# Message passing on a graph: the first 12 gathers of a step run at the end of the one ahead of it

### Which function is being tuned?

```python
for _ in range(3):
    m_in = concatenate([h[src], h[dst], edge_attr], axis=-1)
    m = mlp(m_in, msg_w1, ...)               # three layers, relu between them
    agg = segment_sum(m, dst, num_segments=n)
    h = layernorm(h + mlp(concatenate([h, agg], -1), upd_w1, ...), ln_g, ln_b)
return x + h
```

### Which lines change?

The last thing in a step is now the twelve gathers of the next step's first three chunks (in the last step too, where a further pass could use them). They read a new table `early_table`, which holds a row of zeros and two copies of the rows of the first 23 blocks; its rows are stored block by block beside those of `src_table`, and an edge whose source lies in the last two blocks takes the row of zeros. Those rows are added at the start of the next step by six bfloat16 matmuls per chunk: three parts of each of the two blocks times one-hots of the 1,536 edges' source nodes, made once in step 0. The parts are made by VectorE at the end of a step. The setup loads the first indices edge by edge, writes the row of zeros, and fills one of the two copies with zeros (`LOW` is 23 x 128 = 2944 rows, 1.5 MB). In the loads of a chunk, the edge features now go ahead of the target indices.

```diff
+        early_table = nc.dram_tensor("early_table", [1 + 2 * LOW, P], F32).ap()
...
+                    sp.dma_start(head_rows[:, :], src_pt[:, 0:EARLY * TPC].rearrange("p t -> t p")).then_inc(head_in, 16)
+                sp.dma_start(early_table[0:1, :], x_nm[P - 1:P, FULL, :]).then_inc(stored, 16)
+                sp.dma_start(early_table[1:1 + LOW, :].rearrange("(q p) f -> p q f", p=P // 2),
+                             x_nm[P // 2:P, FULL, :].unsqueeze(1).to_broadcast([P // 2, 2 * TAIL, P])).then_inc(stored, 16)
...
-                sp.wait_ge(stored, 48)
+                sp.wait_ge(head_ready, 1)
+                sp.dma_start(head_short, head_rows_s[:, :]).then_inc(stored, 16)
+                sp.wait_ge(stored, 96)
...
                 def split_features_weights():
                     dve.wait_ge(loaded, 16 * WEIGHT_LOADS)
+                    dve.wait_ge(head_in, 16)
+                    dve.tensor_copy(head_rows_s[:, :], head_rows[:, :]).then_inc(head_ready, 1)
...
+                        def early_indices():
+                            at = early_off[:, 0:1] if s == 1 else float((old if last_step else new) * LOW)
+                            dve.scalar_tensor_tensor(out=early_idx[:, :], in0=head_low[:, :], scalar=at, in1=head_row[:, :],
+                                                     op0=ALU.mult, op1=ALU.add).then_inc(early_ready, 1)
+                        def tail_onehot():
+                            link = Chain(dve, tail_setup)
+                            link(dve.tensor_copy(head_row[:, :], src_sb[:, 0:EARLY * TPC]))
+                            link(dve.tensor_scalar(head_low[:, :], head_row[:, :], float(LOW), None, ALU.is_lt))
+                            link(dve.scalar_tensor_tensor(out=head_row[:, :], in0=head_row[:, :], scalar=1.0, in1=head_low[:, :],
+                                                          op0=ALU.add, op1=ALU.mult))
+                            early_indices()
+                            dve.wait_ge(head_spread, 16)
+                            for b in range(2):
+                                link(dve.tensor_scalar(tail_node[:, b:b + 1], part_iota[:, :], float(LOW + b * P), None, ALU.add))
+                                dve.tensor_scalar(tail_onehots[b], head_bc, tail_node[:, b:b + 1], None, ALU.is_equal)
...
+                        def tail_parts_of():
+                            link = Chain(dve, tail_split)
+                            to, left = tail_parts[new], dst_left[:, :, :]
+                            dve.wait_ge(src_rows_out, TAIL + 1)
+                            dve.wait_ge(third_parts, TAIL + 1)
+                            link(dve.tensor_copy(to[:, :, 0, :], src_rows[:, :, :]))
+                            link(dve.tensor_tensor(left, src_rows[:, :, :], to[:, :, 0, :], ALU.subtract))
+                            link(dve.tensor_copy(to[:, :, 1, :], left))
+                            dve.tensor_tensor(to[:, :, 2, :], left, to[:, :, 1, :], ALU.subtract)
...
-                        with pool.Fori(0, ITERS) as i:
+                        for k in range(early, SLOTS):
+                            gather(0, k, src_old, idx)
+                        with pool.Fori(0, ITERS - 1) as i:
                             for k in range(SLOTS):
...
+                                gather(i + 1, k, src_old, idx)
+                        pool.wait_ge(early_ready, 1)
+                        if not last_step:
+                            pool.wait_ge(early_stored, 16 * TAIL)
+                        for k in range(EARLY):
+                            gather(ITERS, k, early_table, early_idx)
+                        for k in range(EARLY):
+                            for j in range(k * TPC, (k + 1) * TPC):
+                                pool.wait_ge(gathered[j], 16 * (ITERS + (k >= early)))
...
                             sp.wait_ge(src_rows_out, n + 1)
+                            if nb == 1:
+                                sp.dma_start(early_table[bass.ds(b * P + (1 + new * LOW), P), :], src_rows[:, 0, :]).then_inc(early_stored, 16)
...
                             pe.wait_ge(relu1_done, c + 1)
+                            begun = k < early and isinstance(i, int) and i == 0
+                            if begun and k == 0:
+                                tail_rows(0)
+                                tail_rows(1)
+                            elif begun and k >= 2:
+                                tail_rows(k)
                             pe.wait_ge(edge_in_in[k], 16 * (i + 1))
...
+                        def tail_rows(k):
+                            pe.wait_ge(relu1_done, k + 1)
+                            for b in range(2):
+                                for part in range(3):
+                                    pe.matmul(z[k % 2][:, :], tail_parts[old][:, b, part, :],
+                                              tail_onehots[b][:, k * CHUNK:(k + 1) * CHUNK],
+                                              start=(b == 0 and part == 0), stop=False)
```

More of the change, by code:

```diff
@@ L41 @@
 LAG = 3
+EARLY = 3
 EPS = 1e-5
@@ L64, in gnn_program @@
     STEPS = 3
+    TAIL = BLOCKS - 2
+    LOW = TAIL * P
     PAIRS = CWIN // 2
@@ L90, in gnn_program @@
         dst_short = nc.dram_tensor("dst_short", [CHUNKS, CHUNK], I16).ap()
+        early_table = nc.dram_tensor("early_table", [1 + 2 * LOW, P], F32).ap()
+        head_short = nc.dram_tensor("head_short", [EARLY * TPC, P], I16).ap()
         bank_all = ctx.enter_context(nc.psum_tensor("bank", [P, 8, CHUNK], F32))
@@ L173, in gnn_program @@
         dst_rows_s = sb("dst_rows_s", [CHUNKS, CHUNK], I16)
+        head_rows = sb("head_rows", [EARLY * TPC, P], I32)
+        head_rows_s = sb("head_rows_s", [EARLY * TPC, P], I16)
+        head_low = sb("head_low", [P, EARLY * TPC])
+        head_row = sb("head_row", [P, EARLY * TPC])
+        early_idx = sb("early_idx", [P, EARLY * TPC], I32)
+        early_off = sb("early_off", [P, 1])
+        tail_node = sb("tail_node", [P, 2])
         x_nm = sb("x_nm", [P, BLOCKS, P])
@@ L211, in gnn_program @@
         count_bufs = [counts_bf[:, 0, :], counts_bf[:, 1, :], third_buffer]
+        prep_bf = prep[:, :, :].rearrange("p v t -> p (v t)").bitcast(BF16)
+        spare_bf = wide[:, COLS:].bitcast(BF16)
+        HEAD = EARLY * CHUNK
+        tail_onehots = [prep_bf[:, 0:HEAD], spare_bf[:, 0:HEAD]]
+        tail_parts = [prep_bf[:, HEAD + v * 6 * P:HEAD + (v + 1) * 6 * P].rearrange("p (b s f) -> p b s f", b=2, s=3)
+                      for v in range(2)]
+        head_bc = part_left[:, :, :].rearrange("p s n -> p (s n)").bitcast(I16)[:, 0:HEAD]
         key_onehot = wide[:, :].bitcast(BF16)[:, 0:2 * TPC * KEYS].rearrange(
@@ L365, in gnn_program @@
         block_used = sem("block_used")
+        head_in = sem("head_in")
+        head_ready = sem("head_ready")
+        head_spread = sem("head_spread")
+        tail_setup = sem("tail_setup")
+        tail_split = sem("tail_split")
+        early_stored = sem("early_stored")
+        early_ready = sem("early_ready")
         gathered = [sem(f"gathered{j}") for j in range(SLOTS * TPC)]
@@ L368, in gnn_program @@
                     idx_ready, onehot_ready, onehot_t_ready, seg_done, window_added, gathers_begun, z_done, relu1_done, y_done,
-                    relu2_done, keys_ready, counts_cleared, counted, degrees_counted, degrees_added, sums_copied, squared, hidden1_summed, relued, hidden1_done, hidden2_done, updated, biased, sums_read, product1_done, product2_done, product3_done, sampled, measured, rooted, inverted, shifted, normalised, rows_ready, turned, columns_ready, products_ready, src_rows_out, first_parts, left_ready, second_parts, third_parts, gained, kept, windows_ready, based, stats_begun, evacuated, scaled, columns_done, spread, weighted_ready, rows_scaled, columns_rooted, degrees_picked, spread_rooted, columns_inverted, feat_in, feat_split, split_begun, feat_stored, *block_ready, block_used, *dst_bc_in, *dst_win_in, *edge_in_in, *gathered]
+                    relu2_done, keys_ready, counts_cleared, counted, degrees_counted, degrees_added, sums_copied, squared, hidden1_summed, relued, hidden1_done, hidden2_done, updated, biased, sums_read, product1_done, product2_done, product3_done, sampled, measured, rooted, inverted, shifted, normalised, rows_ready, turned, columns_ready, products_ready, src_rows_out, first_parts, left_ready, second_parts, third_parts, gained, kept, windows_ready, based, stats_begun, evacuated, scaled, columns_done, spread, weighted_ready, rows_scaled, columns_rooted, degrees_picked, spread_rooted, columns_inverted, feat_in, feat_split, split_begun, feat_stored, *block_ready, block_used, head_in, head_ready, head_spread, tail_setup, tail_split, early_stored, early_ready, *dst_bc_in, *dst_win_in, *edge_in_in, *gathered]
         nums = sorted(s.num for s in all_sems)
@@ L582, in _ @@
                     sp.dma_start(to, frm).then_inc(loaded, 16)
```

(52 more changed lines are left out.)

### What does the profiler show before the change?

One profiled execution on the slowest core, in us unless ns is written; L12 is line 12 of the kernel. 1 busy time (PEld: TensorE's weight loads), 2 busy tenths in 40 slices (PEclk: granted clock), 3 DMA queues, 4 the chain that ended last, 5 costly groups with the idle time before them and its releaser, 6 DMA issues. The chain is left out here.

```text
span 2327.2 us, 45208 instructions
## 1 busy us (share of the span) xinstructions
PE 1864.8 (80%) x11073; PEld 1408.3 (61%) x11073; DVE 1171.6 (50%) x3551; ACT 731.6 (31%) x1391; POOL 1399.0 (60%) x1436
## 2 busy tenths in 40 slices
PE   3665679999958888888886898888885888888986
PEld 3333334444436777666664676767773677777765
DVE  7999976535243444444442344444443344444443
ACT  6667644434341222222221122222221111111111
POOL 1333334433037777777755777777774777777774
PEclk8889889999968888888885878898787777777777
DMA  2000034442034555555534545545552444555442
GB/s 61 0 0 0 0 82 110 118 119 66 1 113 125 125 133 130 128 132 127 126 88 112 127 124 131 135 127 126 129 133 78 123 119 124 127 127 128 123 125 69
DMA packets 231861, 236.79 MB, mean 102 GB/s; under 512 B 77378, under 2 KB 198668, under 8 KB 231796
## 3 DMA queue, kind: packets, MB, share of 16 engines
q1 hardware_dynamic: 191860, 154.12, 24.9%
q0 software_dynamic: 39936, 81.87, 15.4%
HBM read 201.32 MB, written 34.51 MB: 101 GB/s over the span
## 5 line engine op out<-in xcount | busy, mean ns | idle before, releaser
L1690 POOL DMA_INDIRECT shared<-src_table,idx x1248 | 1187.0, 951 | 442.7 <-issue 379.9
L1739 ACT ACTIVATE shared<-bank,b_col 128x512 f32<-128x512 f32 x312 | 214.3, 687 | 877.1 <-PE bank L1834 873.9
L1834 PE MATMUL bank<-ident,shared 128*128 128x128 f32 x1248 | 286.8, 324 | 202.9 <-DMA shared<-src_table,idx 201.5
L1843 PE MATMUL bank<-w,shared 128*128 128x128 f32 x2496 | 429.8, 328 | 2.6 <-ACT shared L1739 2.6
L1853 PEld LDWEIGHTS bank<-shared 128*128 128x128 f32 x2496 | 396.6, 241 | 30.3 <-issue 17.6
L1853 PE MATMUL bank<-shared 128*128 128x39 f32 x2496 | 390.0, 317 | 20.8 <-DVE shared L1543 13.7
L1834 PEld LDWEIGHTS bank<-ident,shared 128*128 128x128 f32 x1248 | 192.0, 162 | 351.9 <-DMA shared<-src_table,idx 275.9
L1843 PEld LDWEIGHTS bank<-w,shared 128*128 128x128 f32 x2496 | 391.6, 239 | 3.4 <-issue 3.4
L1543 DVE TENSOR_TENSOR shared<-bank,b_neg 128x512 f32<-128x512 f32 x312 | 215.2, 690 | 236.0 <-PE bank L1843 234.2
L1827 PE MATMUL bank<-shared,w1c_pair 96*128 96x512 bf16 x624 | 223.8, 445 | 39.1 <-DMA shared<-edge_table 39.1
L1507 DVE COPY idx<-src_sb 128x4 int32 (+1 forms) x312 | 60.7, 195 | 370.4 <-PE bank L1834 356.8
(11 more groups left out here) (216 smaller groups left out, 1988.8 us busy)
## 6 DMA issues: line engine op xcount, KB each, us to landing
shared<-edge_table SPq DMA_DIRECT2D x312, 192.0 KB
shared<-dst_short SPq DMA_DIRECT2D x312, 117.0 KB
shared<-src_table,idx POOLq DMA_INDIRECT x1248
edge_table<-x_nm SPq DMA_DIRECT2D x104, 128.0 KB, 2.4
shared<-dst_table SPq DMA_DIRECT2D x312, 29.2 KB
x_nm<-in_edge_q SPq DMA_DIRECT2D x13, 512.0 KB, 3.6
edge_table<-x_nm SPq DMA_DIRECT2D x104, 64.0 KB, 1.8
dst_table<-shared SPq DMA_DIRECT2D x47, 96.0 KB
```

Source lines behind the costliest of these rows:

```text
L1690: pool.indirect_dma_start(out=rows[:, j, :], out_offset=None, in_=src_old, in_offset=bass.IndirectOffsetOnAxis(ap=idx[:, j:j + 1].bitcast( ...
L1739: act.activation(r1[:, k % 2, :], z[k % 2][:, :], ACT.Relu, bias=b1_col[:, 0:1]).then_inc(relu1_done, 1)
L1834: ins = pe.matmul(z[k % 2][:, t * P:(t + 1) * P], rows[:, k * TPC + t, :], ident[:, :], start=False, stop=(t == TPC - 1), is_transpose=True)
L1843: ins = pe.matmul(y[k % 2][:, t * P:(t + 1) * P], r1[:, k % 2, t * P:(t + 1) * P], w2[:, :], start=True, stop=True)
```

### How long did it take before?

| what | value |
|---|---|
| median of 3 runs | 2334.12 us (2327.57 to 2339.54) |
| the profiled execution | 2328.86 us, span 2327.2 us |
| TensorE matmul busy | 1864.8 us (80%) |
| GpSimd busy | 1399.0 us (60%), of it 1187.0 us in 1248 gathers |
| VectorE busy | 1171.6 us (50%) |
| ScalarE busy | 731.6 us (31%) |
| mean granted TensorE clock | 0.833 |
| first gather of steps 0, 1, 2 at | 683.21, 1234.33, 1782.54 us |

### Faster or slower?

New time over old: 0.9951, so close to no change.

| | before | after |
|---|---|---|
| median of 14 runs each | 2331.55 us (2327.16 to 2339.54) | 2320.52 us (2313.43 to 2332.26) |
| ratio | | 0.9951, 95% interval 0.9935 to 0.9966 |
| profiled execution | 2328.86 us, span 2327.2 us | 2320.0 us, span 2318.4 us |
| GpSimd busy | 1399.0 us | 1410.1 us |
| TensorE matmul busy | 1864.8 us | 1860.7 us |

The kernel is 11 us faster. The timeline of GpSimd at the boundary of steps 0 and 1, as in the earlier trace rows: last ordinary gather of step 0, first and last early gather, then the first five gathers of step 1.

The account below looks back on a forecast made before the run. GpSimd's gathers were taken to set the pace, with TensorE next at 87% busy. From 2334 us, 20 us saved over two boundaries and 3 us of added setup gave 2317 us, range 2306 to 2328.

Parts of the forecast that it names:

- Gathers set the pace, 1.25 us each: Inside a message step: GpSimd's gathers set the pace, 0.94 us each plus 0.30 us between, 520 us for 416.
- The early gathers end before the next step begins: In the 29.03 us hole at a step's end: twelve gathers take 15 us, some 2 to land, begun about 7 in.
- The last step's unneeded twelve: After the last step: its unneeded gathers run beside the tail; with one-hots of step 0 and extra stores, 0 to 1 us.
- GpSimd then waits some 2.5 us for the first chunk's transposes.: Start of steps 1 and 2: after the first group's four remaining gathers no buffer is free, so GpSimd waits 2.5 us.
- TensorE at the low clock: Start of a step: at 0.50 clock a chunk takes about 5.4 us, chunk 2's one-hots 2.6; 2 to 3 us lost.
- Edge features, 5 us into the step: Start of a step: TensorE's first chunk waits for edge features until 5 us in; one-hots of chunks 0 and 1 fit.
- The way to a slower kernel: After a boundary: lasting low clock returns the head start, setup grows 10 us or more; 2338 us; slower given 0.06.
- Setup: In the setup: VectorE waits for an edge-by-edge index load, SyncE's last store queues behind 1.5 MB of zeros; 3 us.

Follow-up runs that it names:

- four altered kernels: The changed kernel with VectorE's index copies moved up (0.9922), without one-hot matmuls (0.9933), with eight early gathers (0.9935), or with copies moved up and no one-hots (0.9925).

### Why the prediction held, and which of its terms missed

**Main cause.** A step works through chunks of 512 edges in iterations of four slots, with four gathers for each chunk; a slot is free for the next iteration's gathers when VectorE has copied its indices. The change gains because GpSimd's gathers set the pace of a step and the new steps begin with twelve of them done: from first to last ordinary gather, steps 1 and 2 take 513.6 and 514.1 us instead of 521.6 and 520.8. It gains only half of the 15 us per step because VectorE's program prepares all four slots of the first iteration, each after a load of target indices, before it hands out the first indices of the second iteration. That leaves a hole in the gathers: the fourth and fifth of step 1 start 9.79 us apart (9.68 in step 2) in place of 1.25. With two of those index copies moved up, and nothing else changed, the hole fell to 5.09 and 4.30 us and the steps to 509.5 and 508.2 us; that kernel took 2311.96 us in the median, 0.9922 of the kernel before, where the change alone took 0.9951.

**Direction and total.** The forecast was faster, 2317 us, between 2306 and 2328; 2320.52 us were measured. The forecast gain of about 17 us became 11. Per boundary the forecast kept 10 of the 15 us; in the profiled executions the two steps became 8.1 and 6.7 us shorter, and the two boundaries between them 1.1 and 0.8 us longer. The distance in the total is only 3.5 us partly by luck: the forecast started from 2334 us, a median of three runs, and 14 runs gave 2331.55.

**Gathers set the pace, 1.25 us each.** Right. In all six profiled executions (the kernel before, the changed one and four altered ones) the time from the second iteration's first gather of step 1 or 2 to the last gather of the step is 499.6 to 501.2 us, so that a step's length follows from when that gather comes: 20.5 us into step 1 before, 13.5 us with the change. The Trainium skill, "Perfetto Trace Analysis", section "DMA Instruction — SWDGE (GPSIMD)", says that such an instruction's time in the profile ends with the generation of its descriptors and not with the movement of the data. The trace agrees: in the kernel before, the fourth gather of step 1 was over on GpSimd at 1239.36 us, and TensorE could begin on its rows only at 1242.68 us, 3.3 us later (the forecast gave rows 2 us to land).

**The early gathers end before the next step begins.** Right. They began 7.2 us after the last ordinary one and were over 9 us before the next step's first; at the next boundary these were 6.2 and 6.4 us. The last step's unneeded twelve also ran beside its tail: 23.5 us from the last ordinary gather to the end, 23.9 before.

**"GpSimd then waits some 2.5 us for the first chunk's transposes."** This is the term that missed. It was priced at 2.5 us, with 2 to 3 us more for a slow TensorE, 5 us in all; the hole cost 9.79 - 1.25 = 8.5 us. The transposes were not late: they ended at 1246.28 us, 1.7 us after the fourth gather; the copy came at 1252.50. The forecast followed the dependence from the gather to the buffer (a chunk's slot) to the transposes, and not the messenger between them. A slot is handed over by VectorE's index copy, and in program order that copy stands behind the fourth preparation. In the kernel before this held nothing up, as sixteen gathers took 20 us: the copy came 12.7 us after the step's first gather, and the gather that needed it 20.5 us after. But it could be read there, since in the changed kernel the copy came at nearly the same place, 12.6 us after the first gather, with only four gathers, 5 us, ahead of it. The Trainium skill, "DVE: scalar operands, raw-bit mode, write accounting and state across instructions", section "Flops that outlive an instruction", says of VectorE that its queue is one in-order queue; the trace agrees, with a copy that could run and waited 6.2 us behind a preparation that could not.

**TensorE at the low clock.** Wrong as a cost. The forecast took the granted clock of 0.50 of the kernel before for the start of a step, and 2.6 us for the third chunk's six one-hot matmuls, which add the rows of the last two blocks of nodes. With three chunks of rows at hand and the one-hots ahead of them, TensorE was granted 0.78 from 1233 to 1260 us, and those six took 1.3 us. From 1780 to 1807 us, where step 2 starts, it was granted 0.93 in place of 0.50, and the hole there was 9.68 us, as long as the one of step 1. With the one-hots left out the hole stayed at 9.48 us and the time at 2316.69 us, so that TensorE's work there was not on the path.

**Edge features, 5 us into the step.** The number came out by luck. The change issues their load first, and without the one-hots the first edge matmul came 3.8 us after the step's first gather. With the one-hots of the first two chunks ahead of it, which did not quite fit into that wait, it came at 5.1 us. That was hidden too.

**The way to a slower kernel.** The forecast named a low clock that lasts and gives the head start back, with 10 us or more of setup, and priced it at 2338 us; its own terms give 2334 + 10 = 2344 us at least. Neither came: the setup grew by 1 to 2 us, the steps stayed 8.1 and 6.7 us shorter, and the clock from 1300 to 1400 us was 0.79 where it had been 0.81.

**Setup.** The forecast took 3 us for VectorE's wait for the new index load and for the rows of zeros. VectorE begins the next phase at 44.38 us, and at 44.16 to 45.31 us in the four altered kernels, where it was 43.26: 1 to 2 us. The profiled execution came to its first gather 4.4 us late, but the four altered kernels, which share that setup, came there 0.0 to 3.0 us late, so that much of the 4.4 is scatter between executions.

**Boundary.** Not in the forecast. From the last ordinary gather of a step to the first of the next one the change measured 31.08 and 27.36 us for 29.97 and 26.60. In the four altered kernels the two boundaries take 29.3 to 33.3 us and 26.4 to 29.7 us, so a cost of about 1 us per boundary is possible and is not separated from scatter.

### What carries over to other kernels?

When work is moved forward so that an engine has less to do before it needs a buffer back, ask which instruction hands the buffer over, on which engine it sits, and what stands ahead of it in that engine's program. A wait that was hidden behind 20 us of other work becomes the limit when that work is 5 us. Before adding more early work, look for the earliest time at which the next piece can be released: here eight early gathers brought as much as twelve.

### What did the runs show of the hardware that was not expected?

TensorE's granted clock at the start of a step differed between the kernels: 0.50 from 1233 to 1260 us in the kernel before, where it waited for rows; 0.78 with the change; 0.72 with the change but without its one-hots; 0.85 with the change and VectorE's order changed. From 1780 to 1807 us the four were granted 0.50, 0.93, 0.80 and 0.99. The steps begin at slightly different times in these stretches, and what sets the clock is not shown. In the changed kernel two 512-column edge matmuls took 0.60 us at 1245.03 us, after five microseconds of one-hots; in the kernel before the first two took 1.01 us, after 11.53 us without a matmul.

The runs of the changed kernel spread over 19 us (2313.43 to 2332.26), those of the kernel before over 12 us (2327.16 to 2339.54), so a change of this size needs the positions in the trace beside the times.
